# State-space stage: time steps by ScalarE's Softplus, a new lead order and exchanged PSUM banks

## What was changed

The four Softplus parts are made by ScalarE's Softplus function in place of Exp, Ln, Square and VectorE's steps. The first part reads its PSUM pair with the bias directly; the other three are made in place in one group after the fifth decay. Two of the four evacuations of the time-step products, and the evacuation of the second projection and one copy step, change engines. The bank pairs of the sums, decays and C are exchanged, the first two decays go to SBUF, and the order of the lead is changed on TensorE and ScalarE.

```diff
     BC, NROW = 2 * NSTATE, NDT + 2 * NSTATE
     HALVES = NC_ * ALL_BATCH
     UNITS = HALVES * NSTATE
-    SUM_BANK, DECAY_BANKS, C_BANK = 0, (2, 4), 6
+    SUM_BANK, DECAY_BANKS, C_BANK = 6, (4, 0), 2
     B_SLOTS, C_SLOTS, DEPTH, LATE = 3, 2, 3, 3
...
-    e_of, log_of, series = cv.take(NC_, SEQ), cv.take(NC_, SEQ), cv.take(NC_, SEQ)
+    first_decays = cv.take(2, SEQ)
     spare = [flat(x)[:, i * SEQ:(i + 1) * SEQ] for x in (c.a, c.nb) for i in range(2)]
...
     A = NC_ * NSTATE
     neg_a = c.small[:, 0:A].rearrange("p (c n) -> p c n", c=NC_)
     dt_b2 = c.small[:, A:A + NC_]
-    minus_root, warm = (c.small[:, A + NC_ + i:A + NC_ + i + 1] for i in range(2))
-    ROOT = float(np.sqrt(3.0))
+    warm = c.small[:, A + NC_:A + NC_ + 1]
     pair = lambda i: c.psum[:, 2 * i:2 * i + 2, :].rearrange("p a b -> p (a b)")
-    decay = [c.psum[:, x:x + 2, :].rearrange("p a b -> p (a b)") for x in DECAY_BANKS]
+    decay_banks = [c.psum[:, x:x + 2, :].rearrange("p a b -> p (a b)") for x in DECAY_BANKS]
+    decay = lambda m: first_decays[:, m, :] if m < 2 else decay_banks[m % 2]
     c_all = pair(C_BANK // 2)
     tap = lambda k, t: w["conv_w"][:, k * NCONV + t:k * NCONV + t + 1]
 
...
     pool_before = lambda m: sum(by_pool(x) for x in range(m))
     dve_before = lambda m: m - pool_before(m)
 
-    LEAD = [("raw", 0, 0), ("raw", 0, 1), ("gate", 0, 0), ("gate", 0, 1), ("raw", 1, 0), ("gate", 1, 0), ("gate", 1, 1), ("raw", 1, 1),
-            ("proj", 0, 0), ("dt", 0, 0), ("dt", 0, 1), ("proj", 1, 0), ("dt", 1, 0), ("dt", 1, 1)]
-    PAIR = dict(zip(LEAD, [0, 1, 2, 3, 0, 2, 3, 1, 2, 3, 0, 1, 2, 3]))
+    LEAD = [("raw", 0, 0), ("raw", 0, 1), ("gate", 0, 0), ("gate", 0, 1), ("raw", 1, 0), ("gate", 1, 0), ("raw", 1, 1), ("proj", 0, 0),
+            ("gate", 1, 1), ("dt", 0, 0), ("dt", 0, 1), ("proj", 1, 0), ("dt", 1, 0), ("dt", 1, 1)]
+    PAIR = dict(zip(LEAD, [0, 1, 2, 3, 0, 2, 1, 3, 2, 0, 3, 1, 2, 0]))
     done_at = {what: n + 1 for n, what in enumerate(LEAD)}
...
-            gate_block(1, 1)
             pe.wait_ge(s_conv, 2)
             raw(1, 1)
+            pe.wait_ge(s_gate, 2)
+            project(0)
             pe.wait_ge(s_gate, 3)
-            project(0)
-            pe.wait_ge(s_gate, 4)
+            gate_block(1, 1)
+            pe.wait_ge(s_conv, 3)
             time_step(0, 0)
-            pe.wait_ge(s_conv, 3)
+            pe.wait_ge(s_proj, GB)
             time_step(0, 1)
             pe.wait_ge(s_conv, 4)
             project(1)
+            pe.wait_ge(s_gate, 4)
             time_step(1, 0)
+            pe.wait_ge(s_dt, 1)
+            time_step(1, 1)
+
             pe.wait_ge(s_z, 1)
-            time_step(1, 1)
-
-            pe.wait_ge(s_z, 2)
             pe.wait_ge(s_skip, NC_)
             start_sums(0)
-            pe.wait_ge(s_z, NC_ * ALL_BATCH)
+            pe.wait_ge(s_proj, GB * ALL_BATCH)
             for m in range(UNITS):
                 b, k, n = where(m)
                 if not by_pool(m):
...
                 act.wait_ge(s_mid, b + 1)
                 nc.scalar.activation(bc_parts[b][BC:2 * BC, :], bc_middle, ACT.Copy).then_inc(s_mm, 1)
 
-            def exponential(b, k):
-                j = NC_ * b + k
-                act.wait_ge(s_abs, j + 1)
-                nc.scalar.activation(e_of[:, k, :], e_of[:, k, :], ACT.Exp).then_inc(s_exp, 1)
-
-            def logarithm(b, k):
-                j = NC_ * b + k
-                act.wait_ge(s_exp, j + 1)
-                if b:
-                    act.wait_ge(s_dt, j - 1)
-                nc.scalar.activation(log_of[:, k, :], e_of[:, k, :], ACT.Ln, bias=c.one[:, 0:1]).then_inc(s_log, 1)
-                nc.scalar.activation(series[:, k, :], e_of[:, k, :], ACT.Square, scale=1.0 / ROOT, bias=minus_root).then_inc(s_log, 1)
+            def first_softplus():
+                act.wait_ge(s_db, 1)
+                act.wait_ge(s_pp, done_at["dt", 0, 0])
+                nc.scalar.activation(delta[0][:, 0, :], pair(PAIR["dt", 0, 0]), ACT.Softplus, bias=dt_b2[:, 0:1]).then_inc(s_dt, 1)
+
+            def evacuate_step(k):
+                act.wait_ge(s_pp, done_at["dt", 1, k])
+                nc.scalar.activation(delta[1][:, k, :], pair(PAIR["dt", 1, k]), ACT.Identity, bias=dt_b2[:, k:k + 1]).then_inc(s_zl, 1)
+
+            def other_softplus():
+                act.wait_ge(s_z, 1)
+                act.wait_ge(s_zl, NC_)
+                for z in (delta[0][:, 1, :], delta[1][:, 0, :], delta[1][:, 1, :]):
+                    nc.scalar.activation(z, z, ACT.Softplus).then_inc(s_dt, 1)
 
...
                     act.wait_ge(s_dt, NC_ * b + k + 1)
                 if m >= 2:
                     act.wait_ge(s_st, m - 1)
-                nc.scalar.activation(decay[m % 2], delta[b][:, k, :], ACT.Exp, scale=neg_a[:, k, n:n + 1]).then_inc(s_dec, 1)
+                nc.scalar.activation(decay(m), delta[b][:, k, :], ACT.Exp, scale=neg_a[:, k, n:n + 1]).then_inc(s_dec, 1)
 
             first_tap(0, 0)
             first_tap(0, 1)
             silu_gate(0, 0)
+            silu_u(0, 0)
             silu_gate(0, 1)
-            silu_u(0, 0)
             first_tap(1, 0)
             silu_u(0, 1)
             silu_gate(1, 0)
+            first_tap(1, 1)
+            silu_u(1, 0)
+            evacuate_proj(0)
+            high_part(0)
             silu_gate(1, 1)
-            first_tap(1, 1)
-            evacuate_proj(0)
-            silu_u(1, 0)
-            high_part(0)
             silu_u(1, 1)
-            middle_part(0)
-            act.wait_ge(s_db, 2)
-            nc.scalar.activation(warm, minus_root, ACT.Exp)
-            exponential(0, 0)
-            exponential(0, 1)
-            logarithm(0, 0)
-            evacuate_proj(1)
-            logarithm(0, 1)
+            first_softplus()
+            nc.scalar.activation(warm, w["dt_b"][:, 0:1], ACT.Exp)
             act.wait_ge(s_a, 1)
-            act.wait_ge(s_proj, GB * ALL_BATCH)
-            decays(0)
-            act.wait_ge(s_z, NC_ + 1)
-            for m in range(1, UNITS):
+            for m in range(UNITS):
                 decays(m)
-                if m == 2:
+                if m == 1:
+                    evacuate_step(0)
+                    evacuate_step(1)
+                    act.wait_ge(s_zl, NC_)
+                if m == 3:
                     high_part(1)
-                if m == 5:
+                if m == 4:
+                    other_softplus()
+                if m == 8:
                     middle_part(1)
-                if m == 6:
-                    exponential(1, 0)
-                if m == 8:
-                    exponential(1, 1)
-                if m == 10:
-                    logarithm(1, 0)
-                    logarithm(1, 1)
 
...
-                if m == 5:
+                if m == 9:
                     step_input(0, 1)
...
                 dve.wait_ge(s_mid, b + 1)
                 nc.vector.tensor_tensor(bc_parts[b][2 * BC:3 * BC, :], bc_rest, bc_middle, ALU.subtract).then_inc(s_low, 1)
 
-            def evacuate_step(b, k):
-                dve.wait_ge(s_pp, done_at["dt", b, k])
-                nc.vector.tensor_scalar(delta[b][:, k, :], pair(PAIR["dt", b, k]), dt_b2[:, k:k + 1], None, ALU.add).then_inc(s_z, 1)
-
-            def minus_abs(b, k):
-                z = delta[b][:, k, :]
-                dve.wait_ge(s_z, NC_ * b + k + 1)
-                nc.vector.scalar_tensor_tensor(out=e_of[:, k, :], in0=z, scalar=-1.0, in1=z, op0=ALU.mult, op1=ALU.min).then_inc(s_abs, 1)
-
-            def softplus(b, k):
-                j = NC_ * b + k
-                e, log, z, terms = e_of[:, k, :], log_of[:, k, :], delta[b][:, k, :], series[:, k, :]
-                dve.wait_ge(s_log, 2 * (j + 1))
-                ch.mark(nc.vector.scalar_tensor_tensor(out=log, in0=e, scalar=SERIES_BELOW, in1=log, op0=ALU.is_lt, op1=ALU.add))
-                ch.link(nc.vector.scalar_tensor_tensor(out=terms, in0=terms, scalar=13.0 / 16.0, in1=e, op0=ALU.add, op1=ALU.mult))
-                ch.link(nc.vector.tensor_tensor(terms, terms, log, ALU.min))
-                nc.vector.scalar_tensor_tensor(out=z, in0=z, scalar=0.0, in1=terms, op0=ALU.max, op1=ALU.add).then_inc(s_dt, 1)
+            def middle_part():
+                dve.wait_ge(s_rest, 1)
+                nc.vector.tensor_copy(bc_middle, bc_rest).then_inc(s_mid, 1)
+                dve.wait_ge(s_mid, 1)
+                nc.vector.tensor_copy(bc_parts[0][BC:2 * BC, :], bc_middle).then_inc(s_mm, 1)
+
+            def second_step():
+                dve.wait_ge(s_db, 1)
+                dve.wait_ge(s_pp, done_at["dt", 0, 1])
+                nc.vector.tensor_scalar(delta[0][:, 1, :], pair(PAIR["dt", 0, 1]), dt_b2[:, 1:2], None, ALU.add).then_inc(s_z, 1)
+
+            def evacuate_proj():
+                dve.wait_ge(s_pp, done_at["proj", 1, 0])
+                for g in range(GB):
+                    nc.vector.tensor_copy(proj[1][0:NROW, g * GRP:(g + 1) * GRP], c.bank(2 * PAIR["proj", 1, 0] + g)[0:NROW, :]).then_inc(s_proj, 1)
 
```

(46 more changed lines are left out.)

## The program it belongs to

```python
xz = hidden_states @ in_proj_w.T
x, z = jnp.split(xz, 2, axis=-1)
u = silu(causal_conv4(x))
dt_low, Bp, Cp = jnp.split(u @ x_proj_w.T, [DT_RANK, DT_RANK + D_STATE], axis=-1)
dt = dt_low @ dt_proj_w.T + dt_proj_b
delta = jax.nn.softplus(dt + dt_proj_b)
dA = jnp.exp(jnp.einsum('bld,dn->lbdn', delta, A))
dBu = jnp.einsum('bld,bln,bld->lbdn', delta, Bp, u)
state = dA[t] * state + dBu[t]                 # for every t
y[t] = jnp.einsum('bdn,bn->bd', state, C[t])
y = (y + u * D) * jax.nn.silu(z)
out = y @ out_proj_w.T
```

## Where the time went without the edit

| | |
|---|---|
| time, median of 3 runs | 1305.31 us (1296.24 to 1306.95) |
| profiled execution: its own span, slowest core (3) | 1298.1 us |
| spans of the eight cores in it | 1272.1 to 1298.1 us |
| busy over the whole span: PE, DVE | 1033.7 us (80%), 812.4 us (63%) |
| busy over the whole span: ACT, POOL | 498.2 us (38%), 305.4 us (24%) |
| first scan starts, last scan group ends (core 3) | 66.50 us, 318.99 us |
| VectorE's first read-out starts | 69.66 us |
| next stage's first instruction on VectorE | 331.90 us |

### Profiler output for the unedited kernel

One profiled execution on the slowest core, in us unless ns is written; L12 is line 12 of the kernel. 1 busy time (PEld: TensorE's weight loads), 2 busy tenths in 40 slices (PEclk: granted clock), 3 DMA queues, 4 the chain that ended last, 5 costly groups with the idle time before them and its releaser, 6 DMA issues. The chain is left out here.

```text
span 1298.1 us, 15329 instructions; the slowest of 8 cores (1272.1 to 1298.1 us)
## 1 busy us (share of the span) xinstructions
PE 1033.7 (80%) x4992; PEld 497.9 (38%) x4992; DVE 812.4 (63%) x2068; ACT 498.2 (38%) x724; POOL 305.4 (24%) x208
## 2 busy tenths in 40 slices
PE   3847557677767779988958999799994899976978
PEld 2212223222525343444622333466661334332336
DVE  4899898988577563624548886422236789455514
ACT  3835133322310433433321567543432356631343
POOL 0077488888000631410050000000002000020000
PEclk9868789989757989777866899899995689985558
DMA  2345437663400100001063110000024210001000
GB/s 79 105 144 153 140 131 210 194 198 126 161 1 1 36 1 0 1 1 46 17 205 84 39 38 2 9 1 1 1 104 132 49 35 5 2 1 50 2 1 5
DMA packets 26543, 81.46 MB, mean 63 GB/s; under 512 B 5705, under 2 KB 11337, under 8 KB 25625
## 3 DMA queue, kind: packets, MB, share of 16 engines
q1 hardware_dynamic: 25937, 80.15, 20.1%
q10 hardware_dynamic: 528, 0.34, 0.1%
HBM read 74.58 MB, written 3.93 MB: 60 GB/s over the span
## 5 line engine op out<-in xcount | busy, mean ns | idle before, releaser
L684 DVE TENSOR_TENSOR_SCAN scratch<-psum,scratch 128x1024 f32<-128x1024 f32 x64 | 144.9, 2280 | 3.1 <-POOL scratch L605 2.3
L550 ACT ACTIVATE psum<-weights,small 128x1024 f32<-128x1024 f32 x64 | 71.4, 1118 | 164.5 <-DVE scratch L684 164.5
L1440 ACT ACTIVATE scratch<-psum 128x1024 f32<-128x1024 f32 (+1 forms) x96 | 88.4, 953 | 95.9 <-PE psum L1397 63.7
L2343 DVE SCALAR_TENSOR_TENSOR x_stream<-psum,expert_weights,x_stream 128x128 f32<-128x128 f32 x192 | 54.1, 344 | 103.8 <-PE psum L2255 92.4
L427 PE MATMUL psum<-products,constants 128*128 128x512 f32 x176 | 98.5, 692 | 19.5 <-DVE products L692 19.4
L2255 PEld LDWEIGHTS psum<-weights,scratch 128*128 128x128 f32 x832 | 104.4, 200 | 22.1 <-issue 16.6
L2255 PE MATMUL psum<-weights,scratch 128*128 128x128 f32 x832 | 108.3, 286 | 1.6 <-DVE expert_weights L2176 0.5
L1466 DVE TENSOR_REDUCE small<-psum 128x1 f32<-128x512 f32 x128 | 84.8, 686 | 18.9 <-PE psum L1376 17.7
L2300 ACT ACTIVATE scratch<-psum,weights 128x512 f32<-128x512 f32 x80 | 55.0, 687 | 94.5 <-PE psum L2240 94.5
L1376 PE MATMUL psum<-weights 72*128 72x512 bf16 (+3 forms) x192 | 65.8, 397 | 31.8 <-PEq L68 14.0
L2240 PE MATMUL psum<-scratch,weights 128*128 128x512 f32 (+1 forms) x192 | 78.5, 559 | 4.1 <-ACTq L2286 2.5
(11 more groups left out here) (382 smaller groups left out, 1912.3 us busy)
## 6 DMA issues: line engine op xcount, KB each, us to landing
normed<-bc_rows SPq DMA_DIRECT2D x43, 512.0 KB, 5.3
normed_again<-bc_rows SPq DMA_DIRECT2D x31, 512.0 KB, 5.3
normed_t<-bc_rows SPq DMA_DIRECT2D x10, 512.0 KB, 6.4
weights<-in_retention SPq DMA_DIRECT2D x1, 5066.5 KB, 16.8
weights<-in_wide_experts SPq DMA_DIRECT2D x1, 4193.0 KB, 17.1
weights<-in_gated_layer SPq DMA_DIRECT2D x1, 3868.5 KB, 12.3
weights<-k_parts SPq DMA_DIRECT2D x24, 96.0 KB
weights<-q_parts SPq DMA_DIRECT2D x24, 96.0 KB
```

The source lines that it names most:

```text
L550: nc.scalar.activation(decay[m % 2], delta[b][:, k, :], ACT.Exp, scale=neg_a[:, k, n:n + 1]).then_inc(s_dec, 1)
L684: nc.vector.tensor_tensor_scan(state[:, m % DEPTH, :], decay[m % 2], inp[:, m % DEPTH, :], 0.0, ALU.mult, ALU.add).then_inc(s_st, 1)
L1440: nc.scalar.activation(room_of(n, t)[:, 2 * pair:2 * pair + 2, 0:w], c.psum[:, first:first + 2, 0:w], ACT.Exp, scale=SCORE_SCALE).then_inc ...
L2343: ins = nc.vector.scalar_tensor_tensor(out=d, in0=bank[:, t * P:(t + 1) * P], scalar=c.cw_flat[:, bass.ds(g * TG * NE + t * NE + e, 1)], i ...
```

## Measured

The kernel now needs 2.9% less time.

The changed kernel took 1264.58 us (median of 4 runs, 1261.68 to 1275.96) against 1306.13 us before (median of 4, 1296.24 to 1335.64). The ratio is 0.9707, 95% interval 0.9632 to 0.9782: faster by 2.9%, or 28 to 48 us. The ratio is taken from fast runs alone, in which neither die of the chip ran slower than the other at a lower clock, so it differs a little from that of the medians. The forecast was 1274 us, 1262 to 1288.

What follows compares the result with a forecast made beforehand. The prediction took VectorE to bound the stage, with GpSimd close behind. Its terms, 29 us from the loop plus 8 from the lead minus 2 and 4 given back, made 31 us: 1274 us, range 1262 to 1288.

Steps and rivals of the forecast that it cites:

- The loop's bound: State-space loop: VectorE sets the pace; removing three softplus groups and two minus-absolute steps takes away 29.0 us, nearly all on the path.
- What is given back: Deductions from the gain: 2 us for ScalarE's late Softplus calls and 4 us for GpSimd and the row loads.
- The first term: Between fifth and sixth decay: three late Softplus calls on ScalarE, mostly covered by VectorE's scans and steps, charged 2 us.
- The second: Loop: without breaks GpSimd and row loads have no slack, and next stage's weights share the loads; 4 us taken back.
- The lead: Before the loop: first read-out near 61 us instead of 69.7, held by TensorE's late products and spread; gain about 8 us.
- The whole: Whole kernel: 29 + 8 - 2 - 4 = 31 us gained, nearly 1274 us; chance of faster by over 1% 0.93.

## Afterwards

### Why the prediction was right, and in which steps it was not

**The main cause.** The gain comes from taking out VectorE's softplus arithmetic, which stood in the chain of the state-space loop, and ScalarE's Exp, Ln and Square, which stood in the lead before it. The mean loop of the eight cores, from VectorE's first read-out to the next stage, went from 258.8 to 237.3 us. With the Softplus function alone in the old lead it was 236.7 us. With the 14 VectorE steps put back, unread, into the changed kernel it was 261.4 us against 235.7 beside it. That settles the loop from both sides: take the steps out, and it shortens; put them back, and it is as long as before.

**The loop's bound: right.** The forecast read VectorE as the pace, because 29.0 us of its softplus steps stood with almost no idle time before them. Put back into the changed kernel, 24.2 us of such steps (mean of the cores) cost 25.7 us of loop.

**What is given back: near in size, wrong in make-up.** The forecast took off 2 us for three Softplus calls that ScalarE makes between two decays, and 4 us for GpSimd and the row loads. Its 29.0 us of steps were those of the slowest core; in the mean of the cores they were 27.2 us before the change, and the loop gained 21.5, so 5.7 us were given back against 6 forecast. The first term cost nothing: ScalarE was away from the decays for 5.6 us, and no core's next scan waited for it. The second took nearly all: VectorE's waits for GpSimd's scan inputs rose from 1.8 to 6.0 us in the mean, and the second scan took 3.1 us in place of 2.3 because its decays now lie in SBUF. That the sum came near is in part luck. By core the give-back was from nothing (core 3: 29.0 us of steps, 29.9 us of loop gained) to 15 us (core 4: 25.3 and 10.4), and it did not show again: in second executions, on two chips, those waits were 4.3 us for the kernel before and 4.0 us for the changed one, and with the steps put back the loop grew by all of them. Halving the row loads took some 2 us off these waits, so late rows account for a part; GpSimd was 45.78 us busy of 50 in the settled loop on core 3. What sets the rest from one execution to the next stays open.

**The lead: right in size, half wrong in reason.** The forecast gave 8 us, from a first read-out near 61 us held by TensorE; it measured 7.9 us, at 60.6. It credited the gain to the shorter ScalarE work and to the new decay places together. With Softplus alone in the old lead, core 0 reached its first read-out at 58.65 us, against 66.41 before and 57.66 in the changed kernel, and with Softplus alone, as in the changed kernel, it reached the second read-out at 62.10 us. So on that core the new order, the exchanged banks and the decays in SBUF bought nothing that lasted. The 7.8 us have two halves. TensorE got the second projection's result 4.0 us sooner, and its last products then fell into a stretch at 2.4 GHz in place of one at 1.2 GHz, which made them and the first sums 3.8 us shorter. The forecast did not have this second half. The size holds only where the clock is high before the stage: the mean clock granted from 48 to 60 us was 0.72 before and 0.81 after in the first pair, and core 7, with 0.78 in both, gained 7.5 us; in the second executions, on two chips, with 0.65 and 0.64, the first read-out came at 69.7 and 66.6 us, a gain of 3.1 us.

**The whole.** The sum was 31 us; the stage gave 29.4 in the mean of the cores, the median of the runs fell by 41.5, and the interval of the ratio is 28 to 48 us. The measured 1264.58 us are 9 us under the forecast, and that difference does not lie in the changed stage. The slowest core of the two profiled executions gained 12.3 us behind the stage (4.4 in the mean of the cores), and the same changed kernel took 952.1 and then 962.2 us there in two executions. So that part of the 41.5 us can't be put down to the change.

**ScalarE's tables.** A switch of tables showed as a 1.28 us load with the next Activate starting 1.29 us after the load began (69.60 to 70.89), before as after. The Trainium skill, in "ScalarE: Activation LUTs", section "What ACT_TABLE_LOAD costs", has about 1283 ns for the load, which agrees, and adds a drain of about 1380 ns to each switch; in these rows the load began 0.01 us after the Activate ahead of it ended (69.59), so no such time shows, and the measurement decides.

**Steps stretched beside GpSimd.** Before the change, two of the softplus steps took 2650 ns and 2067 ns in the mean in the loop, and 1.22 to 1.23 us in the lead, where GpSimd stood still; one of them took 3.37 us (75.39 to 78.76) beside a GpSimd product that ran from 74.46 to 77.68; the scan with a PSUM operand took 2280 ns whether GpSimd worked or not, and from SBUF alone up to 4.36 us. The Trainium skill, in "GPSIMD Engine Reference", section "1. Specifications", says that GpSimd shares its SBUF interfaces with VectorE and contends with VectorE instructions that have two SBUF inputs; the traces agree. It makes such steps dearer in the loop than their lone duration, so taking them out is worth more, and moving decays from PSUM to SBUF costs up to 2.1 us a scan.

### What to carry to other kernels

Look for arithmetic on the pacing engine that has no idle time before it, and price it by its duration beside its neighbours, not alone; if another engine has one function for it and slack in that stretch, most of the price comes back. Read a start where the first thing waits that the new order can't hurry: the first scan moved by 11.6 us in the mean of the cores (65.3 to 53.7) and the first read-out by 7.9. When a change brings a new function and a new layout together, run the function alone, since here it carried the whole gain. Compare a core with itself or mean with mean: the steps of the slowest core (29.0 us) against the mean gain of the loop (21.5) would have shown 7.5 us given back where 5.7 were.

### What was not expected of the hardware

- One VectorE scan of 128x1024 took 2.28 us with one operand in PSUM and 2.3 to 4.36 us with both in SBUF, the longer ones while GpSimd's products ran beside it. On cores 5 and 6 the second scan started 0.6 and 0.1 us ahead of a GpSimd product: the scan took 2.28 us, and the product 3.87 and 4.31 us in place of 2.35.
- The same program's part behind the stage took 952.1 and 962.2 us in the mean of the cores in two executions; the mean granted clock of the eight cores was about 0.855 in the first and 0.827 in the second.
- On core 0 TensorE waited 4.66 us for ScalarE before the change, nearly all of it at 2.4 GHz, and then ran eight time-step products in 6.55 us, mostly at 1.2 GHz. With the wait cut to 0.68 us the same eight took 3.70 us. The waiting cost 4.0 us and the clock 2.9 more.
- In the lead TensorE is busy almost without a break (11.9 and 11.2 us of 12 from 24 to 48 us on a core before). The granted clock from 48 to 60 us was then 0.81 in the mean of the cores in the first execution of the changed kernel and 0.64 in the second, for the same work. Read by the microsecond, core 0 of the second had 0.50 (1.2 GHz) from 48 to 53 us and a steady 0.81 from 54 to 60. The same eight time-step products took 3.70 us on a core of the first (start 42.70) and 5.95 us on a core of the second (start 46.46).
